# A decoder layer on one core: the front in three units (row 0, row 1, rows 2 and 3) and the expert FFN as a list of items over tiles

## The chip, the core and the metric

One core of one Trainium2 chip runs the whole kernel. The metric is the device time in microseconds. Before the change it is 187.64 us (median of 3 runs, 187.41 to 187.78).

## What is computed

Four rows (batch 4) of 256 positions, width 128. Three sublayers, each followed by a residual sum and a layernorm. The reference, cut to what matters:

```python
def bitlinear(x, w):      # activations rounded to 8 bits, weights to -1, 0, 1
    xn = x * rsqrt(mean(x * x) + eps); s = 127.0 / clip(max(abs(xn)), 1e-05)
    ws = 1.0 / clip(mean(abs(w)), 1e-05)
    return (clip(round(xn * s), -128, 127) / s) @ (clip(round(w * ws), -1, 1) / ws).T
# 1: gated linear recurrence, then a gated MLP of inner width 352
x = rmsnorm(h);  i = bitlinear(x, w_i);  f = lb + (1 - lb) * sigmoid(bitlinear(x, w_f))
o = scan(h_t = f_t * h_t-1 + swish(i_t) * (1 - f_t));  o = rmsnorm(o) * swish(bitlinear(x, w_g))
residual = bitlinear(o, w_o) + h
gate, y = split(bitlinear(rmsnorm(residual), w_gate));  out = residual + bitlinear(swish(gate) * y, w_down)
# 2: cross attention over the row's 256 context positions
scores = Q @ K.T * scale; scores = where(q >= pad & k >= pad, -1e13, scores); out = softmax(scores) @ V @ W.T + b
# 3: eight experts 128 -> 512 -> 128, two of them weighted per position
weights = softmax(masked top 2 of (x @ Wr + br));  h = gelu(x @ W1[e] + b1[e]);  out = sum_e weights[e] * (h @ W2[e] + b2[e])
```

## The kernel before

A tile is 128 positions of one row, so there are 8 tiles, 2 per row. The front (sublayers 1 and 2, and the router of 3) runs for two pairs of rows, k = 0 and k = 1, of 4 tiles each (`PAIR`, `PAIRS`, `PT = 4`). Its stages are named in `STAGES` (in_u ... bias2) and each engine has a function `ab(k, stage)` with its part of it. Most stages are a short exchange: TensorE multiplies or transposes into one of the PSUM banks A[k], B[k], ScalarE copies it out or applies a function, VectorE scales, takes peaks and quantises, GpSimd takes square roots as a power (`root`, `inverse_root`).

The FFN runs over pairs and experts. `fc1(k, e, c)` multiplies chunk c (128 of the 512 hidden columns) of expert e with the pair's 512 positions: three half-precision products (high x high, low x high, high x low) into bank H[n % 2]; ScalarE's `hidden` applies the gelu (line 738) into `hid`, which has two slots. `fc2(k, e, j)` multiplies tile j with the expert's second matrix into bank Y[n % 2], over 4 chunks. It has two forms: unsplit, in float32 (line 1503), for experts 0 to 3 of pair 0; and split (lines 1505 to 1507) for the rest, for which the hidden values are parted into a high half (`hidden_high`, on VectorE for pair 0, on ScalarE for pair 1) and a low half (`hidden_low`, on GpSimd for three chunks of four, on VectorE for one). VectorE's `combine` adds each tile times its gate to `acc` (line 1171), after bias2 has started it. `final` and `final_apply` are the last layernorm, and SP stores each row. The expert weights are parted likewise, once: `whigh` on ScalarE (line 618), `wlow` on VectorE (line 883), two experts each.

The order of the work is written out by hand, one list per engine (`ORDER`); every engine takes its list strictly in order and waits on semaphores. On TensorE the list holds `warm:n` as well, n matmuls on zeroes into bank Y[1] (line 1457), which compute nothing. fc1 of pair 0 begins after x2:0, and pair 1's stages from mlp_q on are strewn among pair 0's experts; those up to res run ahead of the FFN. The order of TensorE around that point:

```
... down:0 warm:26 x1:0 scores:0 warm:3 turn:0 attend:0 out_q:1 warm:13 res:1 warm:4 x2:0 warm:4
fc1:0:0:0 fc1:0:0:1 router:0 fc1:0:0:2 fc1:0:0:3 warm:1 fc1:0:1:0 ... fc2:0:0:3 ... bias2:0 mlp_q:1 ... gate0:1
... fc2:0:5:0 fc1:0:6:3 fc1:0:7:0 fc2:0:5:1 fc1:0:7:1 fc1:0:7:2 x2:1 fc1:0:7:3 ... fc1:1:0:0
```

Lines to follow: transposes of q, x1 and x2 are line 1288, the in-projection 1312, gates 1355 and 1357, scores 1382 (mask) and 1384, bias2 1427, exp 706, the scan 1004, x1 and x2 on VectorE 958, u of the stage o 1012.

## Time and profile before

| | before |
|---|---|
| median of 3 runs | 187.64 us |
| the profiled execution, its own time | 187.65 us |
| its span | 185.8 us |
| TensorE busy | 168.6 us (91%), 1460 matmuls |
| VectorE, ScalarE, GpSimd busy | 132.7 us (71%), 129.7 us (70%), 69.3 us (37%) |
| filler matmuls (line 1457) | 195, 37.4 us busy |
| gelus (line 738) | 64, 47.5 us busy |

The busy time of an engine is a share of the whole span, and says nothing of which half it lies in; the slices and the stretches do. Matmuls overlap, so their price is the distance from one start to the next and not their duration (0.38 us for 512 columns, 0.22 apart). The granted clock of TensorE is given as a share of full speed, 2.4 GHz. In the chain, each piece is what released the next one.

### The profile page before, as it was taken

Reading aid. Unit: us, or ns where it says so; the run is one execution under the profiler, and the core shown is the slowest. Engines: PE = TensorE matmul, PEld = TensorE weight load, DVE = VectorE, ACT = ScalarE, POOL = GpSimd, SP = SyncE. Lnnn points to the kernel's source line nnn. Section 1 sums busy time; section 2 is a strip of 40 time slices with the busy share of each in tenths; the row PEclk is TensorE's granted clock in tenths of the full one; section 3 lists DMA queues with packets and bytes.
Section 4 is the critical chain, followed back from the end, with each engine's and each line's share of the span. In section 5 each row is a group of like instructions: output and inputs, shape, how many; then the busy total and the mean of one; then the engine's idle time right before and its main releaser. Section 6 shows DMA issues by size and latency. Waiting matters only on the chain.

```text
span 185.8 us, 4076 instructions
## 1 busy us (share of the span) xinstructions
PE 168.6 (91%) x1460; PEld 120.5 (65%) x1462; DVE 132.7 (71%) x442; ACT 129.7 (70%) x301; POOL 69.3 (37%) x73
## 2 busy tenths in 40 slices
PE   4987988968999899999999999899999999999970
...
DMA  4999920000000000000000000000000000002001
...
DMA packets 11142, 7.17 MB, mean 39 GB/s; under 512 B 907, under 2 KB 10099, under 8 KB 11123
## 3 DMA queue, kind: packets, MB, share of 16 engines
...
## 4 chain that ended last, share of the span: by engine, by line
PE 57%; DVE 6%; ACT 5%; issue 3%; POOL 1%; POOLq 0%; DVEq 0%
PE Y L1503 8%; PE H L1473 8%; PE H L1477 7%; PE H L1474 7%; PE Y L1505 5%; PE Y L1506 5%; PE Y L1507 5%; PE B L1288 2%; ACT hid L738 1%; PE A L1427 1%; PE Y L1457 1%; ACT w_hi L618 1%; PE B L1384 1%; PE A L1384 1%; DVE peak_z L1060 1%
## 5 line engine op out<-in xcount | busy, mean ns | idle before, releaser
L738 ACT ACTIVATE hid<-H,b_T,w_in_scale 128x512 f32<-128x512 f32 x64 | 47.5, 773 | 13.4 <-PE H L1477 13.4
L574 POOL TENSOR_TENSOR wide<-hid,h_hi 128x512 f16<-128x512 f32 x34 | 40.8, 1220 | 28.5 <-ACT h_hi L745 14.8
L1457 PE MATMUL Y<-idle 128*128 128x384 bf16 x195 | 37.4, 344 | 2.4 <-POOL ident L513 2.4
L1505 PE MATMUL Y<-w_hi,h_hi 128*128 128x128 f16 x176 | 30.7, 219 | 0.0
L1507 PE MATMUL Y<-w_hi,wide 128*128 128x128 f16 x176 | 30.7, 219 | 0.0
L1506 PE MATMUL Y<-w_lo,h_hi 128*128 128x128 f16 x176 | 30.7, 219 | 0.0
L1457 PEld LDWEIGHTS Y<-idle 128*128 128x128 bf16 x195 | 20.0, 104 | 15.5 <-issue 2.9
L1473 PE MATMUL H<-x_hi,w_hi 128*128 128x512 f16 x64 | 24.3, 379 | 0.5 <-ACT hid L738 0.4
L1477 PE MATMUL H<-x_lo,w_hi 128*128 128x512 f16 x64 | 24.3, 379 | 0.0
L1474 PE MATMUL H<-x_hi,w_lo 128*128 128x512 f16 x64 | 24.2, 379 | 0.0
L1154 DVE TENSOR_TENSOR wide<-hid,h_hi 128x512 f16<-128x512 f32 x14 | 10.2, 738 | 18.5 <-ACT h_hi L745 18.5
L745 ACT ACTIVATE h_hi<-hid 128x512 f16<-128x512 f32 x32 | 18.8, 622 | 1.2 <-PE Y L1507 0.7
L1505 PEld LDWEIGHTS Y<-w_hi,h_hi 128*128 128x128 f16 x176 | 17.3, 98 | 2.5
L1506 PEld LDWEIGHTS Y<-w_lo,h_hi 128*128 128x128 f16 x176 | 17.2, 98 | 2.5
L1507 PEld LDWEIGHTS Y<-w_hi,wide 128*128 128x128 f16 x176 | 17.2, 98 | 0.0
L1503 PEld LDWEIGHTS Y<-w_sb,hid 128*128 128x128 f32 x128 | 15.5, 192 | 1.1 <-ACT hid L738 0.3
L1503 PE MATMUL Y<-w_sb,hid 128*128 128x128 f32 x128 | 15.8, 275 | 0.0
L1171 DVE SCALAR_TENSOR_TENSOR acc<-Y,gate_s,acc 128x128 f32<-128x128 f32 x44 | 12.4, 343 | 1.1 <-PE Y L1507 0.9
L1477 PEld LDWEIGHTS H<-x_lo,w_hi 128*128 128x128 f16 x64 | 6.2, 98 | 8.0 <-DVE x_lo L1110 0.5
L883 DVE SCALAR_TENSOR_TENSOR w_lo<-w_sb,w_up,w_hi 128x1024 f16<-128x1024 f32 x8 | 10.0, 1275 | 0.0
L529 POOL TENSOR_TENSOR rstd<-lnv,minus_half 128x4 f32<-128x4 f32 x4 | 4.0, 1009 | 16.0 <-DVE lnv L953 16.0
L1473 PEld LDWEIGHTS H<-x_hi,w_hi 128*128 128x128 f16 x64 | 6.3, 99 | 5.4 <-ACT hid L738 1.6
...
## 6 DMA issues: line engine op xcount, KB each, us to landing
...
```

The lines of the kernel that those rows point to most:

```text
L574: v.tensor_tensor(h_lo[:, slot, c, :], hid[:, e % 2, c, :], h_hi[:, slot, c, :], ALU.subtract).then_inc(h_lo_pool, 1)
L738: a.activation(hid[:, e % 2, c, :], H[n % HBANKS][:], ACT.Gelu, scale=w_in_scale[:, g, 0, l:l + 1], bias=b1_T[:, e * CHUNKS + c:e * CHUNKS ...
L745: a.activation(h_hi[:, split_number(k, e) % 2, c, :], hid[:, e % 2, c, :], ACT.Copy).then_inc(h_hi_act, 1)
L1171: v.scalar_tensor_tensor(acc[:, k, j, :], Y[n % YBANKS][:, j, :], gate[:, j, e:e + 1], acc[:, k, j, :], ALU.mult, ALU.add).then_inc(combin ...
L1457: t_.matmul(warm, idle[:, 0:P], idle[:, 0:(PT - 1) * P], start=True, stop=True)
L1473: t_.matmul(bank[:], w_hi[0][:, e, cols], hi, start=True, stop=False)
L1474: t_.matmul(bank[:], w_lo[0][:, e, cols], hi, start=False, stop=False)
L1477: t_.matmul(bank[:], w_hi[0][:, e, cols], lo, start=False, stop=True).then_inc(fc1_done, 1)
L1503: last = t_.matmul(bank, hid[:, e % 2, c, cols], w_sb[1][:, e, rows], start=(c == 0), stop=(c == CHUNKS - 1))
L1505: t_.matmul(bank, h_hi[:, slot, c, cols], w_hi[1][:, e, rows], start=(c == 0), stop=False)
L1506: t_.matmul(bank, h_hi[:, slot, c, cols], w_lo[1][:, e, rows], start=False, stop=False)
L1507: last = t_.matmul(bank, h_lo[:, slot, c, cols], w_hi[1][:, e, rows], start=False, stop=(c == CHUNKS - 1))
```

## The change

The front runs in three units in place of two: row 0 alone, row 1 alone, rows 2 and 3 (`UNIT_ROWS = (1, 1, 2)`, with `PT[k]` tiles, `TILE0[k]` the first). Tensors that were allocated per pair are now whole tensors over 8 tiles, of which a unit takes its part. x is loaded in three parts; the third goes out behind the first load of expert weights. The context stays in two loads and two halves.

The FFN is a list of 22 items (first tile, last tile, expert): experts 0 to 5 on row 0; 6 and 7 on rows 0 and 1; 0 to 5 on row 1; all eight on rows 2 and 3. Items over one row take products, gelus and halves of 256 columns in place of 512. Items 0 to 7 are unsplit, 8 to 21 split; the high half is on VectorE for items 8 to 13 and on ScalarE from 14 on.

Further: the copies of the turned ternary weights (`ternary_move`, `move_small`) go from VectorE to ScalarE; the context is transposed through bank H[0] in place of B[k]; the mask is made in one step (the square root of the large number in both factors) in place of two; row 2 and 3's bank A[0] and B[0] are those of row 0, so in_q:2 waits for acc_started of row 0 and in_deq:2 for its gwT_moved; row 1's second gate tile waits for the first, on one pair of banks; TensorE starts with four products on zeroes as soon as two constants are set, in place of waiting for the identity; 128 fillers in place of 195; and all four lists are new.

```diff
-PAIR, PAIRS, HBANKS, YBANKS = 2, BATCH // 2, 2, 2
+UNIT_ROWS = (1, 1, 2)
+UNITS, HBANKS, YBANKS, HID_SLOTS = len(UNIT_ROWS), 2, 2, 2
+SPLIT_FROM = 8
+EARLY = 6
+ITEMS = ([(0, 2, e) for e in range(EARLY)] + [(0, 4, e) for e in range(EARLY, EXPERTS)]
+         + [(2, 4, e) for e in range(EARLY)] + [(4, 8, e) for e in range(EXPERTS)])
 ORDER = {
     "PE": """
...
+        warm:30 means:0 warm:8 turn_w:0 warm:5 ctx:0 means:1 warm:2 in_q:0 in_deq:0 warm:3 if:0 ctx:1 warm:7 in_q:1
+        g:0 in_deq:1 turn_w:1 if:1 o:0 turn_small vw:0 gram:0 g:1 warm:3 out_q:0 warm:3 res:0 sum_w:0 vw:1 mlp_q:0
+        gate0:0 warm:5 gate1:0 o:1 gram:1 sum_w:1 warm:3 z_q0:0 z_q1:0 warm:4 down:0 warm:19 x1:0 scores:0 warm:8
+        turn:0 out_q:1 warm:3 res:1 attend:0 warm:19 x2:0 router:0 fc1:0:0 fc1:0:1 warm:6 mlp_q:1 fc1:0:2 gate0:1
+        fc1:0:3 fc1:1:0 turn_gates:0 fc1:1:1 fc1:1:2 gate1:1 fc1:1:3 bias2:0 in_deq:2 fc2:0:0 fc2:0:1 fc1:2:0
+        fc1:2:1 in_q:2 fc1:2:2 fc1:2:3 if:2 z_q0:1 z_q1:1 fc2:1:0 down:1 fc1:3:0 fc1:3:1 g:2 fc2:1:1 fc2:2:0 fc2:2:1
+        x1:1 fc1:3:2 scores:1 fc1:3:3 turn:1 fc1:4:0 fc1:4:1 attend:1 fc1:4:2 o:2 fc1:4:3 fc1:5:0 fc2:3:0 fc2:3:1
+        fc2:4:0 x2:1 fc1:5:1 fc1:5:2 fc2:4:1 fc1:5:3 fc1:6:0 router:1 out_q:2 fc1:6:1 res:2 fc1:6:2 fc1:6:3 fc2:5:0
+        fc2:5:1 fc1:7:0 turn_gates:1 fc1:7:1 fc1:7:2 fc2:6:0 fc2:6:1 mlp_q:2 bias2:1 gate0:2 gate1:2 fc1:7:3 fc2:6:2
+        gate2:2 fc2:6:3 fc1:8:0 gate3:2 fc2:7:0 fc2:7:1 fc2:7:2 fc1:8:1 fc1:8:2 fc1:8:3 fc2:7:3 z_q0:2 z_q1:2 z_q2:2
+        z_q3:2 fc1:9:0 down:2 fc1:9:1 fc1:9:2 fc1:9:3 fc2:8:0 fc1:10:0 fc1:10:1 fc1:10:2 fc2:8:1 fc1:10:3 fc1:11:0
+        x1:2 fc1:11:1 fc1:11:2 scores:2 fc2:9:0 fc2:9:1 turn:2 fc1:11:3 attend:2 fc1:12:0 fc1:12:1 fc2:10:0 fc1:12:2
+        fc1:12:3 fc1:13:0 fc1:13:1 fc2:10:1 fc1:13:2 fc1:13:3 x2:2 fc2:11:0 fc2:11:1 fc1:14:0 fc1:14:1 fc1:14:2
...
     "ACT": """
+        ... o:1 whigh:0:0 out_var:1 whigh:1:0 x1:0 whigh:1:1 whigh:1:2 softmax:0 turn:0 out_q:1
+        whigh:0:1 whigh:0:2 gelu_table res:1 mlp_var:1 x2:0 x2_t:0 gelu:0:0 router:0 gelu:0:1 mlp_q:1 gelu:0:2
+        gate0:1 gelu:0:3 gelu:1:0 gelu:1:1 turn_gates:0 gate1:1 gelu:1:2 gelu:1:3 zsq0:1 zsq1:1 whigh:0:3 in_deq:2
...
     "DVE": """
+        ... wlow:0:0 scores:0 out_q:1 wlow:1:0 res:1 turn:0 ln2:0 mlp_peak:1 x2:0 in_deq:2 mlp_var:1
+        x2_lo:0 router:0 mlp_q:1 weigh:0 gate0:1 wlow:0:1 gate1:1 zsq0:1 zsq1:1 z_var:1 wlow:0:2 bias2:0 combine:0
...
-        A = [pb(f"A{s}", [P, 512]) for s in range(PAIRS)]
+        A, B = A + A[0:1], B + B[0:1]
+        GATE_BANKS = (((A[0], B[0]), (H[0], H[1])), ((A[1], B[1]), (A[1], B[1])), ((A[0], B[0]), (A[1], B[1])))
...
                 elif stage == "in_q":
+                    if k == 2:
+                        pe.wait_ge(acc_started, 1)
                     transpose_tiles(A[k], q["in"][k], q_ready["in"], k).then_inc(qT_ready["in"], 1)
                 elif stage == "in_deq":
-                    pe.wait_ge(ctxT_moved, k + 1)
+                    if k == 2:
+                        pe.wait_ge(gwT_moved, 1)
...
-            def fc1(k, e, c):
+            def fc1(n, c):
+                t0, t1, e = ITEMS[n]
+                x_hi, x_lo = x2_hi[:, t0 * P:t1 * P], x2_lo[:, t0 * P:t1 * P]
...
+            for bank in A[:2] + B[:2]:
+                t_.matmul(bank[:], idle[:, 0:P], idle[:], start=True, stop=True)
```

## Rows read from the trace of the kernel before

**Rows 1.** Busy tenths in 40 slices of 4.65 us, page, part 2

```profile
PE   4987988968999899999999999899999999999970
...
DMA  4999920000000000000000000000000000002001
```

**Rows 2.** Stretches, all engines: length; busy us (instructions) each; granted clock; DMA share, GB/s

```profile
0.00:75.00 75.00, 65.06 (x444) 42.31 (x447) 57.30 (x207) 46.34 (x148) 19.51 (x30) 1.00 0.30 86
75.00:127.20 52.20, 50.98 (x392) 38.07 (x393) 42.77 (x131) 40.04 (x83) 15.99 (x14) 1.00 0.00 1
127.20:180.20 53.00, 52.40 (x627) 40.08 (x625) 29.70 (x94) 43.29 (x71) 32.40 (x28) 1.00 0.02 7
180.20:185.80 5.60, 0.19 (x4) 0.01 (x1) 2.91 (x12) 0.00 (x0) 1.42 (x2) 0.97 0.16 47
```

**Rows 3.** The same view for line 1457 alone, ahead of 75 us

```profile
0.00:75.00 75.00, 37.02 (x194) 19.85 (x194) 1.00 0.30 86
```

**Rows 4.** Chain that ended last: start us, duration us, engine, tile, line, count

```profile
63.39 0.11 PE A L1382
...
95.28 3.57 PE Y L1503 x32
...
169.64 0.22 PE H L1473
169.86 0.22 PE H L1474
...
176.78 0.06 PE Y L1505
```

**Rows 5.** TensorE by time (start us, duration us), then line 1457's durations in ns

```profile
16.60 0.92 PE L1288 MATMUL A<-ident,q_d 128*128 128x128 f32 x4
...
41.94 0.60 PE L1288 MATMUL B<-ident,q_d 128*128 128x128 f32 x4
...
73.10 1.10 PE L1288 MATMUL B<-ident,xt 128*128 128x128 f32 x4
...
74.98 0.38 PE L1473 MATMUL H<-x_hi,w_hi 128*128 128x512 f16 x1
...
89.06 0.66 PE L1288 MATMUL B<-ident,q_d 128*128 128x128 f32 x4
...
127.00 0.60 PE L1288 MATMUL B<-ident,xt 128*128 128x128 f32 x4
...
L1457 PE MATMUL Y<-idle x195: 322/326/527, 2.4 to 78.6; 128*128 128x384 bf16 x195
```

**Rows 6.** VectorE by time, stages scan, o, x1 and w_lo of the first pair

```profile
24.05 1.27 DVE L1004 TENSOR_TENSOR_SCAN deq_bc<-wide 128x256 f32<-128x256 f32 x2
...
27.35 0.69 DVE L1012 TENSOR_TENSOR u<-A,wide 128x512 f32<-128x512 f32 x1
...
60.48 1.12 DVE L958 TENSOR_SCALAR q_d<-u,mv,rstd 128x128 f32<-128x128 f32 x4 [1.12 <-POOL rstd L529]
...
66.95 1.26 DVE L883 SCALAR_TENSOR_TENSOR w_lo<-w_sb,w_up,w_hi 128x1024 f16<-128x1024 f32 x1
```

**Rows 7.** GpSimd by time, the power for 4 columns and for 2

```profile
51.44 1.01 POOL L525 TENSOR_TENSOR root_z<-var_z,half 128x4 f32<-128x4 f32 x1 [4.97 <-DVE var_z L902]
...
180.44 0.70 POOL L582 TENSOR_TENSOR frstd<-flnv,minus_half 128x2 f32<-128x2 f32 x1 [4.39 <-DVE flnv L1188]
```

**Rows 8.** ScalarE by time, w_hi, table loads, exp and gelu

```profile
67.83 2.17 ACT L618 ACTIVATE w_hi<-w_sb,w_up 128x1024 f16<-128x1024 f32 x2
...
113.53 1.28 ACT L706 ACT_TABLE_LOAD   x1
...
115.16 0.47 ACT L706 ACTIVATE prob<-A,negmax 128x256 f32<-128x256 f32 x1 [0.34 <-DVE negmax L1091]
...
117.28 1.28 ACT L738 ACT_TABLE_LOAD   x1
118.57 0.78 ACT L738 ACTIVATE hid<-H,b_T,w_in_scale 128x512 f32<-128x512 f32 x1
```

More of the change, by code:

```diff
@@ L32 @@
 NORM_GROUPS = 2
-PT = PAIR * TILES
+PT = tuple(rows * TILES for rows in UNIT_ROWS)
+TILE0 = tuple(row * TILES for row in ROW0)
+ALL_TILES = BATCH * TILES
+BLOCKS = 2 * LOADS // NORM_GROUPS
+ROWS, ROW_TILES = 2, 2 * TILES
 TERNARY = ((0, 1, 2, 3), (4, 5))
```

917 lines of the change are left out of this document (469 added, 448 removed), and 3 rows, old and new, of the table STAGES.

## The prediction, made before the changed kernel was run

> **What bounds the kernel now.** I read the busy slices first, then the stretches, then the order of work on TensorE. TensorE's slices show two halves [rows 1]: up to slice 16 (75 us) it has weaker slices, afterwards it stands at nine tenths or more but for one slice, until 180 us. The stretches say what that means [rows 2]. Ahead of 75 us TensorE's 65.06 us hold 37.02 us of L1457, matmuls on zeroes that compute nothing [rows 3]; real work fills less than half, and VectorE and ScalarE are busy for 57.3 and 46.3 of the 75 us [rows 2]. From 75.0 to 180.2 us it is busy 103.4 of 105.2 us, with one such filler. The reader is to see a front that is a chain of dependent small steps (a latency) and an FFN that is TensorE's own work (a throughput). The first expert product is at 74.98 us and the last ends at 180.2 [rows 2, 5]. The last 5.6 us are the closing layernorm and its store [rows 2].
>
> So span = start of the FFN (call it S, 75.0) + TensorE work after S + its stalls + 5.6. The profiled time, 187.65 us, is 1.85 above the span of 185.8 and 0.01 above the median; I keep 1.85.
>
> **TensorE's work after S.** Prices from the chain [rows 4]: one 128x512 product 0.22 us (0.216 from the starts 169.64 and 169.86), so a chunk of fc1 over 4 tiles is 3 x 0.216 = 0.65 us and an expert 2.6; an unsplit fc2 tile is 3.57 / 4 = 0.89 us; a split one 12 x 0.056 = 0.67 us. The change keeps the number of expert columns. Half-wide products take 0.11 us (L1382, 256 columns) [rows 4], half of 0.22, so narrow items cost TensorE nothing. What it adds behind S:
> - rows 2 and 3 now do in_deq to res there: 0.44 + 0.44 + 0.43 + 0.24 + 0.44 + 0.44 + 0.23 = 2.7 us (four transposes 0.44, the others in proportion);
> - row 1 does mlp_q to x2 there: before, the second pair paid about 9.4 us for these (transposes 0.45, gates 1.2, z_q 1.3, down 0.7, x1 0.45, scores 2.2, turn 0.9, attend 1.8, x2 0.45); half of it is 4.7;
> - 20 instead of 16 unsplit tile products: 4 x (0.89 - 0.67) = 0.9; and six fillers instead of one, 0.8.
> Together 9.1 us. If nothing else happened, S would have to fall by 9.1 us for a draw, to 65.9.
>
> **Where S goes.** The first unit is one row. Its steps shrink by kind: a VectorE operation over 512 columns is 0.69 us, a quartet of 128-wide ones 1.12 [rows 6], and both about halve; the scan of two rows (1.27) becomes one (0.63) [rows 6]; the power on GpSimd is 1.01 us for 4 columns and 0.70 for 2 [rows 7], and six of those lie on the chain. By landmarks, before -> expected:
> - input projection 19.5 -> 16.5: in_q:0 no longer stands behind mean_w:1 on VectorE, copies and quantising halve;
> - product u of "o" 27.35 [rows 6] -> 22.8: scan, sigmoids, swish and squares save 3, but the copies of the ternary weights (turn_w), 1.9 us of VectorE before, now stand on ScalarE ahead of the squares of o and give 1.5 back;
> - mlp_q transposes 41.9 [rows 5] -> 33.4: halves, two powers, and the masks, the sum of squares of the expert weights and vw, which VectorE still does between;
> - x1 60.5 [rows 6] -> 44.3: two gate tiles fewer (each about 1.1 of VectorE), half of z's squares, quantising and copies, half of down's pass (2.65 -> 1.45), three powers at 0.3;
> - first expert product 74.98 -> 57.0: 14.5 us become 12.7. The halves would give 4, but ScalarE has four w_hi copies (1.09 each) [rows 8], the gelu table and row 1's squares queued ahead of x2:0, and router:0 now stands in front of fc1:0:0 on TensorE.
> S = 57.0. Checks: VectorE's pieces in the new order up to x2_lo:0 add up to about 42 us; starting at 5 us with its 8 to 13 us of waiting (before: 57.3 busy of 70) this is 55 to 60. DMA was busy until about 24 us [rows 1]. The gram of the first weights moves from 34.8 to about 24 us and needs only half of the loads; x of rows 2 and 3 now goes out behind the first load and is wanted at about 22. Both I cost at nothing; without that cover they cost up to 2 us. Bounds for S: 54.5 and 61.
>
> **Whether TensorE can be kept full.** Here is the price of the change. Rows 2 and 3 now run their whole front behind S, and items 14 to 21 (half the FFN) wait for their x2. I follow that unit. in_deq:2 and in_q:2 on TensorE now wait for gwT_moved and acc_started of row 0 (they share banks A[0], B[0]); behind them stand fc1:2:2 and all later items. VectorE does bias2:0 behind two gate tiles and two w_lo copies (1.26 each [rows 6]), so in_q:2 comes at about S+10, with 8 to 9 us of work on TensorE until there. From in_q to mlp_q the first pair took 25.3 us (16.60 to 41.94) and from mlp_q to x2 31.2 (41.94 to 73.10), without gelus in between; the second pair took 37.9 for the latter (89.06 to 127.00) [rows 5], and there TensorE itself was full (50.98 of the 52.2 us from 75 to 127.2) [rows 2]. Now TensorE has only 27 us of work queued from mlp_q:2 to x2:2, so it isn't what stretches this; ScalarE and VectorE are. I take 27.5 and 32.5, nearer to the free rows than to the full one: x2:2 at S+70 = 127.0. TensorE's queued work up to there is fc1 20.8 + fc2 21.8 + stages 19.2 + filler 1.0 = 63 us, so some 7 us of stalls.
> Are the others too full for that? VectorE was busy 42.77 us and ScalarE 40.04 from 75 to 127.2 [rows 2]. Counting the new order from x2:0 to x2:2 (front of rows 2 and 3, row 1 from mlp_q, five w_lo copies, 26 combines, 16 half-wide high copies) I get about 60 us for each of 70, 85%, against 82% and 77% before. A gelu over 512 columns is 0.78 us and an exp over 256 is 0.47 [rows 8]; at that price 48 half-wide gelus cost 4 us more than 24 whole ones. This and two table switches are ScalarE's price.
>
> One row speaks against splitting the softmax into three: around the second pair's exps ScalarE loads a table of 1.28 us and loads back in 1.28, with the first gelu right behind [rows 8]. Two units now have exps behind S, so one pair of loads more: 2.6 us, in the 60 above. The Trainium skill (ScalarE: Activation LUTs, What ACT_TABLE_LOAD costs) puts a switch at 1283 ns plus a drain of 1380 ns, 2.66 us, and its rules say to group functions by table; by it the extra pair would cost 5.3. The trace agrees with the load and shows no second part here: after the load ending at 118.56 the gelu starts at 118.57.
>
> **Behind x2:2.** fc1 20.8, fc2 of items 11 to 21 (6 + 32 tiles) 25.3, router, turn_gates and bias2 2.4: 48.5 us; the wait for the last low half 0.6 as before, 0.7 of small waits while item 14 starts: 49.8. Before, the same stretch was 53.0 with 10 tiles left over from the pair before [rows 2].
>
> **Sum.** 57.0 + 70.0 + 49.8 + 5.6 = 182.4, + 1.85 = 184.2 us: 3.4 less than 187.65. The draw is at x2:2 = 187.65 - 57.25 = 130.4 us.
>
> **Rivals.**
> - *TensorE stays full.* The unit comes as fast as the free rows or faster (its stages over 512 columns are the same) and stalls stay near 1 us: 57 + 64 + 57.25 = 178.2. For it: the second pair never made TensorE wait over 1 us. Against: 27 us of queued work cannot cover the 31.2 us that mlp_q to x2 took unhindered. 14%.
> - *Rows 2 and 3 come late (slower).* Place: the two ranges in_q:2 to mlp_q:2 and mlp_q:2 to x2:2 on ScalarE and VectorE. If they stretch as the second pair's did, 25.3 x 37.9 / 31.2 = 31 and 38, x2:2 is at 57 + 10 + 31 + 38 = 136 and the time is 193.3; it decides from 130.4, that is from 3.4 us more than I take. For it: 85% load in three strict queues. Against: the stretch of before was TensorE's. 19%.
> - *The early start is not had.* The front is bound by fixed latencies and by ScalarE's queue, so that half tiles give little: S = 62, time 189.2. For it: the powers, the table load and the DMA at the head don't halve. 8%.
> - *The clock falls.* In every stretch to 180 us the granted clock was 1.00 [rows 2], the level of 2.4 GHz, and the filler matmuls were there. With 128 instead of 195 fillers and waits inside the FFN TensorE may fall to 1.2 GHz for a while: each 6 us at that level lose 3 us of work; once or twice, 187.2 to 190. The price is from the head of the kernel, where a filler lasted 527 ns against 326 at the median [rows 5], 0.2 us more on 0.16 of pitch. The Trainium skill (TensorE: Matmul & The Clock Gate, HAM oscillation) warns of this for idle gaps between bursts. By it a wait as long as I expect in one piece would do it; I expect pieces of 0.5 to 2 us, and before, gaps up to 1.6 us ahead of 75 us left the clock at 1.00. 5%.
> - *The forecast.* 181 to 187.2: 54%.
>
> **How the numbers follow.** A difference under 0.2% is about what a measurement of this kernel can't tell from none: 187.27 to 188.0. The forecast and the first rival are faster, and a few hundredths of the slow ones' low ends too: 0.69. Slower 0.25, the rest 0.06. Ends of the unknown costs: S 54.5 with 66 us gives 177.8; S 61 with 79 gives 197. With the chances above, 178.0 to 190.5 holds eight in ten.
>
> **What would show it.** First expert product at 57 (54.5 to 61); in_q:2 at S+10; mlp_q:2 at S+37; x2:2 at 127 (120 to 130 for faster); idle time of TensorE between S and x2:2 near 7 us, most of it behind gate3:2, released by ScalarE or VectorE; from x2:2 to the last product 49.8; 5.6 behind it; six table loads instead of four; granted clock 1.00 from 12 us on. The prediction is wrong if S is over 61, if x2:2 comes past 130, or if items 14 to 21 are held by the low halves on GpSimd.

## The result and the profile after

The changed kernel takes 195.98 us (median of 4 runs, 194.81 to 196.17), the kernel before 187.52 us beside it (4 runs, 187.17 to 187.78): the ratio is 1.044, 95% interval 1.040 to 1.048. It is 4.4% slower, where 184.2 us was forecast and a range of 178.0 to 190.5.

The profiled execution took 194.81 us with a span of 192.8. Its page has, in part 2, busy tenths in 40 slices of 4.82 us and TensorE's granted clock; the slices of before are [rows 1]:

```profile
PE   6989754959897999779989988998999999999970
...
PEclk9999995797999999969999999999999999999996
```

TensorE's slices have a hole at 24 to 34 us, a smaller one at 39 to 43 and two between 77 and 87, and the granted clock, 1.00 in every stretch of before up to its last product [rows 2], has a 5, a 7, another 7 and, in slice 18, a 6. The stretches, cut at the first expert product (S), at the transposes of x2:2 and at the last product, answer to [rows 2] (length; busy us and instructions of TensorE, its weight loads, VectorE, ScalarE and GpSimd; granted clock; DMA share and GB/s):

```profile
0.00:60.40 60.40, 47.01 (x313) 31.04 (x314) 43.17 (x181) 37.38 (x123) 19.68 (x35) 0.92 0.39 107
60.40:136.60 76.20, 69.83 (x570) 55.24 (x570) 62.66 (x221) 63.45 (x155) 22.16 (x26) 0.98 0.01 2
136.60:187.20 50.60, 49.77 (x578) 37.17 (x576) 33.28 (x91) 42.28 (x70) 32.98 (x30) 1.00 0.02 7
187.20:192.80 5.60, 0.10 (x2) 0.00 (x0) 2.81 (x12) 0.00 (x0) 1.42 (x2) 0.71 0.16 47
```

The FFN does begin 14.5 us earlier (60.4 instead of 75.0). Then TensorE needs 76.2 us to reach x2:2, and 50.6 behind it. TensorE by time (start us, duration us) gives the landmarks that answer to [rows 5]: in_q:0, the first input projection (if:0), the first expert product, in_q:2, mlp_q:2 and x2:2:

```profile
14.27 0.38 PE L1355 MATMUL A<-ident,q_d 128*128 128x128 f32 x2
...
15.66 0.27 PE L1387 MATMUL B<-qT_d,attn_T 128*128 128x256 bf16 x1
...
60.44 0.27 PE L1546 MATMUL H<-x_hi,w_hi 128*128 128x256 f16 x1
...
70.33 0.66 PE L1355 MATMUL A<-ident,q_d 128*128 128x128 f32 x4
...
103.52 0.44 PE L1355 MATMUL B<-ident,q_d 128*128 128x128 f32 x2 [0.22 <-DVE q_d L1005]
...
136.62 0.60 PE L1355 MATMUL B<-ident,xt 128*128 128x128 f32 x4
```

Set beside the forecast, the profiled time of 194.81 is off by 10.6 us, made up so: the first input projection (if:0) at 15.66 instead of 16.5, -0.8; from there to S 44.8 instead of 40.5, +4.3; in_q:2 at S+9.9 instead of S+10, -0.1; in_q:2 to mlp_q:2 33.2 instead of 27.5, +5.7; mlp_q:2 to x2:2 33.1 instead of 32.5, +0.6; behind x2:2 50.6 instead of 49.8, +0.8; the last 5.6 as forecast; 2.0 around the span instead of 1.85. Two terms carry it: if:0 to S, and in_q:2 to mlp_q:2.

What the clock did is read from short windows of the same view:

```profile
26.00:29.00 3.00, 0.63 (x5) 0.11 (x2) 2.50 (x9) 2.04 (x12) 0.83 (x1) 1.00 0.00 0
29.00:30.00 1.00, 0.00 (x0) 0.00 (x0) 0.89 (x6) 1.00 (x8) 0.06 (x1) 0.55 0.00 0
30.00:35.00 5.00, 2.95 (x13) 2.56 (x14) 4.29 (x17) 1.77 (x11) 3.07 (x4) 0.50 0.00 0
...
42.00:43.00 1.00, 1.00 (x9) 0.82 (x8) 0.93 (x10) 0.64 (x3) 0.00 (x0) 0.88 0.00 0
43.00:47.00 4.00, 4.00 (x20) 2.35 (x19) 2.86 (x15) 2.12 (x8) 1.39 (x2) 0.60 0.00 0
...
84.00:87.00 3.00, 3.00 (x15) 2.81 (x15) 0.82 (x4) 1.11 (x3) 1.27 (x1) 0.50 0.00 0
```

Three times it is at 0.50, the level of 1.2 GHz: from 29.1 to 35.7, from 42.8 to 46.2, and from about 84 to 87. What TensorE did ahead of each is in its rows; the bracket is the idle time before a row and what ended it:

```profile
26.34 0.28 PE L1410 MATMUL A<-attn_T,qT_d 128*128 128x128 bf16 x2
31.57 0.59 PE L1526 MATMUL Y<-w_sumsq,ones 128*128 128x4 f32 x2 [4.94 <-DVE w_sumsq L919]
32.02 2.05 PE L1466 MATMUL H<-xw_T,ctx_T 128*128 128x128 f32 x8
33.86 0.42 PE L1355 MATMUL B<-ident,q_d 128*128 128x128 f32 x1
```

```profile
81.15 0.89 PE L1473 MATMUL B<-ident,prob 128*128 128x128 f32 x4 [1.05 <-ACT prob L793]
83.97 2.08 PE L1483 MATMUL A<-vw,wide 128*128 128x128 f32 x8
```

The first fall comes inside a wait: sum_w:0 waits 4.94 us for VectorE's squares of the weights. Then vw:1 takes 2.05 us at the low clock, and mlp_q:0 stands behind it although its input was ready at 32.3. The second comes behind one: sum_w:1 waits 2.25 us for the same operation until 41.3, and the clock falls at 42.8, among fillers and short products. The third: 1.05 us ahead of turn:1 and 1.12 ahead of the next fc1, around row 1's exps and the two table loads on either side of them (at 78.98 and 81.57). VectorE's rows show why the first wait is so long, with the key masks (L870) and other small steps ahead of the squares (L917, L919):

```profile
28.30 1.14 DVE L870 TENSOR_SCALAR padded<-pos,pad_f 128x256 bf16<-128x256 f32 x4
...
30.11 0.69 DVE L917 TENSOR_TENSOR gram<-Y,ident 128x512 f32<-128x512 f32 x1
30.83 0.69 DVE L919 TENSOR_REDUCE w_sumsq<-gram 128x4 f32<-128x512 f32 x1
```

One more group, by line and form between S and x2:2 (busy us, mean ns | idle before, and its releasers):

```profile
L823 ACT ACTIVATE hid<-H,b_T,w_in_scale 128x256 f32<-128x256 f32 x47 | 25.0, 564 | 7.0 <-PE H L1551 6.0
...
L1546 PE MATMUL H<-x_hi,w_hi 128*128 128x256 f16 x48 | 13.4, 278 | 3.1 <-ACT hid L823 2.9
```

A half-wide gelu costs 0.56 us, not the 0.47 that I took from an exp.

### The profile page after: what moved, and what is told of

The parts are those of the page before. It is cut to its first block and busy times, and to the rows that moved or that the text cites. A ratio compares the mean times of both kernels' runs of the same rounds, so it can differ in the third digit from the quotient of the medians.

```text
span 192.8 us, 4272 instructions
## 1 busy us (share of the span) xinstructions
PE 166.7 (86%) x1457; PEld 123.5 (64%) x1457; DVE 141.9 (74%) x502; ACT 143.1 (74%) x347; POOL 76.2 (40%) x92
## 5 line engine op out<-in xcount | busy, mean ns | idle before, releaser
L823 ACT ACTIVATE hid<-H,b_T,w_in_scale 128x256 f32<-128x256 f32 (+1 forms) x88 | 55.2, 658 | 10.8 <-PE H L1551 9.5
L647 POOL TENSOR_TENSOR wide<-hid,h_hi 128x512 f16<-128x512 f32 (+1 forms) x41 | 39.9, 987 | 31.4 <-DVE h_hi L1221 20.2
L1546 PE MATMUL H<-x_hi,w_hi 128*128 128x256 f16 (+1 forms) x88 | 28.6, 325 | 3.9 <-ACT hid L823 3.8
L1551 PE MATMUL H<-x_lo,w_hi 128*128 128x256 f16 (+1 forms) x88 | 28.5, 324 | 0.0
L1547 PE MATMUL H<-x_hi,w_lo 128*128 128x256 f16 (+1 forms) x88 | 28.4, 323 | 0.0
L1532 PE MATMUL Y<-idle 128*128 128x384 bf16 x128 | 25.9, 350 | 0.0
L1228 DVE TENSOR_TENSOR wide<-hid,h_hi 128x512 f16<-128x512 f32 (+1 forms) x15 | 13.1, 881 | 12.2 <-ACT h_hi L831 12.0
L1575 PE MATMUL Y<-w_sb,hid 128*128 128x128 f32 x160 | 19.7, 275 | 0.0
L1532 PEld LDWEIGHTS Y<-idle 128*128 128x128 bf16 x128 | 13.5, 108 | 8.7 <-issue 2.7
L1546 PEld LDWEIGHTS H<-x_hi,w_hi 128*128 128x128 f16 x88 | 8.8, 100 | 10.9 <-ACT hid L823 9.1
L602 POOL TENSOR_TENSOR rstd<-lnv,minus_half 128x2 f32<-128x2 f32 (+1 forms) x6 | 4.8, 802 | 15.0 <-DVE lnv L1023 9.5
```

The source lines that it names most:

```text
L647: v.tensor_tensor(h_lo[:, n % 2, c, 0:cols], hid[:, n % 2, c, 0:cols], h_hi[:, n % 2, c, 0:cols], ALU.subtract).then_inc(h_lo_pool, 1)
L823: a.activation(hid[:, n % 2, c, 0:cols], H[c % HBANKS][:, 0:cols], ACT.Gelu, scale=w_in_scale[:, g, 0, l:l + 1], bias=b1_T[:, e * CHUNKS + ...
L1532: t_.matmul(warm, idle[:, 0:P], idle[:, 0:3 * P], start=True, stop=True)
L1546: t_.matmul(bank, w_hi[0][:, e, cols], x_hi, start=True, stop=False)
L1547: t_.matmul(bank, w_lo[0][:, e, cols], x_hi, start=False, stop=False)
L1551: t_.matmul(bank, w_hi[0][:, e, cols], x_lo, start=False, stop=True).then_inc(fc1_done, 1)
```

## The experiments

All times are medians with their range; each ratio is against the kernel before, measured beside it (187.36 to 187.87 us). Differences between versions are read from landmarks of the profiled runs too, counted from in_q:0, since the start of that step moves by up to 1.4 us from one execution to the next (13.94 to 15.37 us). The forecast has no in_q:0 but if:0, which stands 1.4 us behind it (15.66 and 14.27 in the kernel after); its 40.5 us from if:0 to S are 41.9 from in_q:0.

| kernel | time, us | ratio (95%) | in_q:0 to S | in_q:2 to mlp_q:2 | S to x2:2 |
|---|---|---|---|---|---|
| forecast | 184.2 | | 41.9 | 27.5 | 70.0 |
| after | 195.98 | 1.044 (1.040-1.048) | 46.2 | 33.2 | 76.2 |
| e1 front filled | 191.97 (191.77-192.26) | 1.024 (1.021-1.027) | 43.3 | 33.0 | 76.1 |
| e2 FFN filled | 193.21 (192.67-194.90) | 1.029 (1.025-1.034) | 45.6 | 31.8 | 75.9 |
| e3 both filled | 191.16 (190.68-193.06) | 1.021 (1.015-1.028) | 43.4 | 31.8 | 74.8 |
| e4 linear copy | 191.83 (191.21-192.40) | 1.023 (1.019-1.027) | 46.3 | 30.5 | 72.4 |
| e17 both filled, linear copy | 189.47 (188.64-189.63) | 1.010 (1.007-1.013) | 43.3 | 31.2 | 73.1 |
| e7 both filled, short gelus | 190.46 (190.16-192.54) | 1.016 (1.008-1.025) | 43.3 | 31.5 | 74.3 |
| e18 both filled, short w_lo | 190.75 (190.69-190.93) | 1.018 (1.015-1.021) | 43.3 | 31.8 | 74.7 |
| e5 both filled, copies moved | 192.32 (192.04-192.76) | 1.024 (1.018-1.030) | 43.3 | 33.7 | 76.7 |
| e9 both filled, scan first | 193.10 (192.70-194.87) | 1.031 (1.024-1.039) | 43.3 | 33.6 | 76.7 |
| e16 both filled, early in_q:2 | 196.14 (195.91-196.43) | 1.047 (1.044-1.049) | 44.4 | | 79.4 |

**The clock: e1, e2, e3.** Fillers, matmuls on zeroes that compute nothing, put where TensorE stood idle. e1:

```diff
-        ... warm:3 res:0 sum_w:0 vw:1 mlp_q:0
+        ... warm:3 res:0 warm:28 sum_w:0 vw:1 mlp_q:0
-        gate0:0 warm:5 gate1:0 o:1 gram:1 sum_w:1 warm:3 z_q0:0
+        gate0:0 warm:5 gate1:0 o:1 gram:1 warm:12 sum_w:1 warm:3 z_q0:0
```

> The kernel after the change, with 28 filler matmuls (0.16 us each) between res:0 and sum_w:0 and 12 between gram:1 and sum_w:1, where TensorE stood idle for 4.94 and 2.25 us; nothing else differs. Theory A (the idle stretches let the clock fall, and the front pays for it): granted clock 1.00 from 20 to 60 us, vw:1 in about 1.1 us instead of 2.05, mlp_q:0 at 32.9 instead of 33.86, x1:0 near 46.5 instead of 48.48, first expert product at 57.5 to 58.5 instead of 60.44, and the whole 2 to 3 us shorter than the kernel after the change (195.98): 193 to 194. Theory B (the front is set by the queues of VectorE and ScalarE, and the clock is beside the point): the clock is back, but the first expert product is at 60 and the time at 195.5 to 196.5.

Measured: 191.97, 4.0 us less than after (3.0 between the profiled runs). The granted clock is 1.00 from 26.6 to 60 us, vw:1 takes 1.14 us instead of 2.05, and S is 43.3 us behind in_q:0 instead of 46.2:

```profile
26.60:60.00 33.40, 29.82 (x214) 19.40 (x214) 28.36 (x122) 22.51 (x72) 11.86 (x14) 1.00 0.00 1
```

Theory A holds; the gain is 1 us more than the 2 to 3 it expected. The wait for the squares is still there; it is only filled. So these 2.8 us were the low clock's and not the wait's.

e2 does the same in the FFN. `spare` writes the half of a result bank that half-wide items leave free:

```diff
-        x1:1 fc1:3:2 scores:1 fc1:3:3 turn:1 fc1:4:0
+        x1:1 fc1:3:2 scores:1 fc1:3:3 spare:9 turn:1 spare:9 fc1:4:0
+            def spare(count):
+                for _ in range(count):
+                    t_.matmul(Y[1][:, 2:4, :].rearrange("p j d -> p (j d)"), idle[:, 0:P], idle[:, 0:2 * P],
+                              start=True, stop=True)
```

> The kernel after the change, with 9 filler matmuls of 256 columns (0.11 us each) ahead of turn:1 and 9 ahead of fc1:4:0, where TensorE waited 1.05 us for the exps and 1.12 us for the gelu behind the table load. Theory A: the granted clock stays at 1.00 from 80 to 90 us, attend:1 takes 1.1 us instead of 2.08, ScalarE's wait of 1.89 us ahead of the next gelu shrinks to under 1, and rows 2 and 3 reach x2 1 to 2 us earlier: 194 to 195. Theory B: TensorE has slack in this stretch, and the time is within 0.5 us of 195.98.

Measured: 193.21, 2.8 us less than after; in_q:2 to mlp_q:2 falls from 33.2 to 31.8. From 80 to 92 us the clock is at 1.00. Theory A holds, with 0.8 us more gain than it allowed. In the profiled run, the longest of the four at 194.9, it fell instead for a while from 60 us, behind a wait of 1.4 us ahead of router:0 (0.75 in the window 60:64), which the same wait in the kernel after (1.35 us) had not brought about. So fillers in one place don't settle the clock elsewhere. The mean granted clock of the four executions is 0.968 to 0.970, so it doesn't explain why this one is the longest.

> Both sets of fillers. Theory A: the two gains add up, granted clock 1.00 throughout to 185 us, time 191.5 to 193. Theory B: under 1 us of gain in all. Either way over 187.5: the clock explains at most half of the miss of 11.8 us against 184.2, and the rest is ScalarE's and VectorE's queues from in_q:2 to mlp_q:2 (33.2 us instead of the 27.5 forecast).

Measured: 191.16, 4.8 us less than after (4.2 from in_q:0 to x2:2 in the profiled runs), slightly better than expected; the two gains overlap and don't add up to 6.8. The clock is at 1.00 in every stretch up to the last product:

```profile
0.00:58.70 58.70, 51.56 (x353) 33.02 (x354) 42.98 (x181) 37.45 (x123) 19.69 (x35) 1.00 0.41 110
58.70:133.50 74.80, 70.37 (x589) 55.56 (x589) 62.71 (x221) 63.52 (x155) 22.11 (x26) 1.00 0.01 1
133.50:184.10 50.60, 49.76 (x578) 37.16 (x576) 33.29 (x91) 42.33 (x70) 32.99 (x30) 1.00 0.03 7
```

The kernel is still 2.1% slower than before. The clock is 4.8 of the 8.5 us that the change costs.

**The other way round: e8.** The kernel before without 63 of its 195 fillers:

```diff
-        gate3:0 warm:37 z_q0:0
+        gate3:0 z_q0:0
-        down:0 warm:26 x1:0
+        down:0 x1:0
```

> The kernel before the change, without its 37 fillers ahead of z_q0:0 and its 26 ahead of x1:0 (gaps of 6.2 and 4.4 us on TensorE in their place). Theory A: the clock falls to 1.2 GHz here too, in the stretch from 50 to 75 us, the first expert product comes at 76.5 to 78 instead of 74.98, and the kernel takes 189.5 to 191 instead of 187.5. Rival (the front waits for VectorE and ScalarE, and TensorE's few real products at the lower clock cost next to nothing): within 0.5 us of 187.5.

Measured: 191.56 us (189.98 to 193.95), ratio 1.017 (1.009 to 1.026), with the first expert product at 77.34, 61.9 us behind in_q:0 instead of 58.4. The view by time and the windows:

```profile
52.20 0.90 PE L1363 MATMUL A<-ident,wide 128*128 128x128 f32 x3 [6.25 <-DVE wide L1070]
...
61.67 1.24 PE L1288 MATMUL B<-ident,q_d 128*128 128x128 f32 x4 [4.28 <-DVE q_d L958]
```

```profile
50.00:54.00 4.00, 1.80 (x9) 1.78 (x10) 3.36 (x18) 1.74 (x3) 1.01 (x1) 0.50 0.00 0
...
62.00:66.00 4.00, 3.31 (x12) 2.14 (x12) 2.78 (x22) 2.67 (x3) 0.00 (x0) 0.50 0.00 0
```

Theory A holds here too, with 0.6 us more than its range: the fillers of the old front were worth some 4 us, 3.5 of them at the first expert product. The Trainium skill (TensorE: Matmul & The Clock Gate, HAM oscillation) says that TensorE falls back to half its clock when it idles between bursts; both traces agree. The Trainium skill (TensorE: Matmul & The Clock Gate, A second HAM failure mode) adds that frequent short idles between groups of matmuls do it too, and the third fall of the kernel after, behind gaps of 1.05 and 1.12 us, agrees with that.

**What ScalarE and VectorE carry: e4, e12, e17, e7, e18.** e4 takes the table loads away from between the gelus, in row 1 and in rows 2 and 3, whose attention becomes another function:

```diff
-  a.activation(prob[k][:, j, :], ..., ACT.Exp, bias=...
+  a.activation(prob[k][:, j, :], ..., ACT.Identity if k else ACT.Exp, bias=...
```

> The kernel after the change, with the exponential of the softmax of row 1 and of rows 2 and 3 replaced by a linear copy (scale, bias and row sum kept), so that ScalarE loads no table between gelus; these rows' attention is thereby another function, while the exp of row 0 stays. Four table loads of 1.28 us go: 5.1 us of ScalarE, 2.6 of them ahead of u of o of rows 2 and 3 and 2.6 ahead of their x2. Theory C (ScalarE's queue carries rows 2 and 3): x2:2 comes 3 to 5 us earlier than 136.62 and the time falls to 191 to 193; with no gap of over 1 us around turn:1 the clock stays up at 80 to 90 us too. Rival (the loads lie in ScalarE's slack): under 1 us of gain, over 195.

Measured: 191.83, 4.1 us less than after, as theory C expected. But the gaps around turn:1 went too, and with them the third fall of the clock (1.00 from 78 to 90 us). So e12 and e17 ask the question with the clock held up:

> Both sets of fillers (191.16 us) and the linear copy in place of the exps of row 1 and of rows 2 and 3 (no table loads between gelus; these rows' attention is another function), so that the price of the loads is read without a clock that falls with them. Alone the copy gave 4.1 us, with the clock up again behind S. Theory C, its loads on the chain of rows 2 and 3: 187.5 to 189, x2:2 at 71 to 72.5 us behind the first expert product instead of 74.8. If the 4.1 us of before were mostly the clock: 190 to 191.

Measured: 188.33, 191.37, 191.38 and 221.02 us, too far apart to choose between the two; the last, the profiled one, had a granted clock of 0.75 throughout. e17 is the same kernel once more:

> The same kernel as the run with both fillers and the linear copy in place of the exps, measured again, since three of its four executions were on a chip with a lower clock throughout. The one that was not gave 188.33 us. Theory C: 187.5 to 189, x2:2 at 71 to 72.5 us behind the first expert product. If the 4.1 us of the copy alone were mostly the clock: 190 to 191.

Measured: 189.47, 1.7 us less than e3; S to x2:2 is 73.1 instead of 74.8. That is between the two ranges, just past theory C's end (189) and its x2:2 (72.5): the loads do hold the chain, but four of 1.28 us, 5.1 us of ScalarE, cost only 1.7 us of time.

e7 takes 4.4 us from ScalarE's gelus (143.3 to 138.9 us busy up to 186 us):

```diff
+                if n >= 2 and cols == SEQ:
+                    cols = P
                 a.activation(hid[:, n % 2, c, 0:cols], H[c % HBANKS][:, 0:cols], ACT.Gelu, ...
```

> The kernel with both sets of fillers, in which every gelu of a half-wide item from the third item on computes only 128 of its 256 columns (the rest of the hidden tile keeps older values, so part of the expert's work is left out). It takes about 0.15 us from each of some 44 gelus, 6 to 7 us of ScalarE, all of it ahead of x2:2, and leaves every order as it is. Theory E (the half-wide gelus are what holds TensorE and ScalarE up to x2:2): S to x2:2 falls by 3 to 6 us, time 185.5 to 188. Theory D: TensorE's small waits for gelus go, but rows 2 and 3 wait for VectorE as before: 0.5 to 2 us, 189 to 190.7.

Measured: 190.46, 0.7 less than e3, with ranges that overlap; S to x2:2 is 74.3 instead of 74.8. Theory E falls, and the time is in the range of its rival, that these rows wait for VectorE.

e18 takes the load from VectorE:

```diff
+                cs = slice(0, HIDDEN) if n == 0 else slice(0, 64)
-                v.scalar_tensor_tensor(w_lo[m][:, es, :], w_sb[m][:, es, :], ...
+                v.scalar_tensor_tensor(w_lo[m][:, es, cs], w_sb[m][:, es, cs], ...
```

> The kernel with both sets of fillers (191.16 us), in which six of VectorE's eight w_lo copies compute 64 of 1024 columns (the products read w_hi in their place, so the low parts of six of eight experts' weights are wrong; TensorE's work is the same). It takes about 1.1 us from each of five copies that stand among the steps of rows 1 to 3 between S and out_q:2, some 5.5 us of VectorE, and leaves every order as it is; the short gelus took 4 us from ScalarE and gave 0.7. If VectorE's load is what stretches in_q:2 to mlp_q:2 (forecast 27.5, 31.75 with both fillers): 28.5 to 30 there, x2:2 at 71 to 72.5 us behind the first expert product, time 188 to 189.5. If it is the chain of small steps of two units that wait for each other in turn, whatever stands between them: 30.5 to 31.5, time 190.3 to 191.

Measured: 190.75, 0.4 less than e3. VectorE is busy 21.8 instead of 26.2 us from 60 to 90, and in_q:2 to mlp_q:2 stays at 31.8. The second reading holds: neither engine's load sets the pace of rows 2 and 3. The trace of e18 shows what took the place of the load. The product on GpSimd that the scan of rows 2 and 3 needs ends at 77.62 (76.11 + 1.51), but VectorE first waits for row 1's scores and row 1's exps, and the scan comes at 79.50:

```profile
76.11 1.51 POOL L616 TENSOR_TENSOR wide<-wide 128x512 f32<-128x512 f32 x1 [1.58 <-DVE wide L1063]
```

```profile
77.64 0.69 DVE L1165 TENSOR_REDUCE negmax<-A 128x2 f32<-128x512 f32 x1 [1.16 <-PE A L1461]
...
79.42 0.17 DVE L1169 RECIPROCAL rsum<-prob_sum 128x2 f32<-128x2 f32 x1 [0.31 <-ACT prob L793]
79.50 1.27 DVE L1078 TENSOR_TENSOR_SCAN deq_bc<-wide 128x256 f32<-128x256 f32 x2
```

**Moving work in the queues: e5, e6, e9, e10, e11.** All start from e3. e5 moves five weight copies out of the way of rows 2 and 3:

```diff
 ACT
-        zsq0:1 zsq1:1 whigh:0:3 in_deq:2 ... gelu:4:0 gelu:4:1 gelu:4:2
+        zsq0:1 zsq1:1 in_deq:2 ... gelu:4:0 gelu:4:1 whigh:0:3 gelu:4:2
 DVE
-        z_var:1 wlow:0:2 bias2:0 combine:0 z_inv:1 quant_z:1 wlow:0:3 if:2 down:1 combine:1 x1:1 wlow:1:1
-        swish:2 scores:1 combine:2 wlow:1:2 turn:1 scan:2 gain:2 ln2:1 o:2 out_peak:2 x2:1 out_var:2 x2_lo:1
+        z_var:1 bias2:0 combine:0 z_inv:1 quant_z:1 if:2 down:1 combine:1 x1:1 swish:2 wlow:0:2 scores:1
+        combine:2 turn:1 scan:2 gain:2 wlow:1:1 ln2:1 o:2 out_peak:2 x2:1 out_var:2 wlow:0:3 x2_lo:1
```

> The kernel of the run with both sets of fillers (191.16 us), with four of the copies that split the expert weights moved out of the way of rows 2 and 3: ScalarE's w_hi of the fourth load (1.1 us) from ahead of in_deq:2 to behind the seventeenth gelu, VectorE's three w_lo copies of 1.28 us that stand ahead of if:2 and of scan:2 behind the steps of these rows that they held, and the one ahead of bias2:0 (on which in_q:2 waits) behind swish:2. No work is added or removed. Theory D (rows 2 and 3 are late because single queues do other work ahead of their steps): in_q:2 to mlp_q:2 falls from 31.75 us to 28 to 29.5, x2:2 comes 3 to 5 us earlier against the first expert product (74.8 us in the run with both fillers), time 186.5 to 188.5. Rival (the queues are simply full, so what is moved away lands on the same chain later): under 1 us, 190 to 191.

Measured: 192.32, 1.2 us more than e3, in_q:2 to mlp_q:2 at 33.7. Theory D falls. The rival is right in kind (what was moved away lands on the chain later), but it had 190 to 191, so this order is worse than either said. e6, with in_q:2 two chunks earlier, gave 192.59 (191.91 to 194.93): no difference.

> As the run before it, and in_q:2 and if:2 of rows 2 and 3 stand two fc1 chunks earlier on TensorE, the copy of in_q:2 ahead of two gelus on ScalarE. Theory D: another 0.5 to 1 us, 186 to 188. Rival: no difference, since VectorE sets the pace of these rows (within 0.3 us of the run before it).

e9 puts the scan of rows 2 and 3 ahead of row 1's scores on VectorE, two w_lo copies behind them, and o:2 ahead of attend:1 (TensorE) and of two gelus (ScalarE):

```diff
 DVE
-        x1:1 wlow:1:1 swish:2 scores:1 combine:2 wlow:1:2 turn:1 scan:2 gain:2 ln2:1 o:2
+        x1:1 swish:2 scan:2 scores:1 gain:2 combine:2 turn:1 wlow:1:1 o:2
```

> The kernel with both sets of fillers (191.16 us), in which rows 2 and 3 no longer stand behind row 1's softmax: on VectorE the scan goes ahead of row 1's scores and turn (which wait for the table load and the exps), two w_lo copies go behind them, and o:2 goes ahead of attend:1 on TensorE and ahead of two gelus on ScalarE. No work is added or removed. Theory F (in the strict queues rows 2 and 3 wait for row 1's chain and its table load): in_q:2 to mlp_q:2 falls from 31.75 to about 30, x2:2 comes 1 to 2.5 us earlier against the first expert product, time 188.5 to 190.3. Rival G (what one unit gains the other loses: row 1's x2 comes later, fc1 of the seventh item waits for it, and TensorE is no further): within 0.5 us of 191.16.

Measured: 193.10, 1.9 us more than e3: worse than rival G said. In its trace the scan waits 1.23 us for GpSimd's swish product, the maximum of row 1's scores comes 1 us later for it (79.03 instead of 78.09), and x2:1 comes 1.7 us later (89.25 instead of 87.51, both with in_q:0 at 15.36). e10 reorders the front (the core of it; behind it attend:0 goes ahead of res:1, router:0 behind two fc1 chunks and two w_hi copies further back):

```diff
 PE
-        res:0 warm:28 sum_w:0 vw:1 mlp_q:0 gate0:0 warm:5 gate1:0
+        res:0 vw:1 warm:17 mlp_q:0 warm:2 gate0:0 sum_w:0 warm:4 gate1:0
 DVE
-        res:0 mlp_peak:0 key_masks mlp_var:0 gain:1 gram:0 mlp_q:0 total_w:0 in_var:2 scan:1 vw:1 gate0:0
+        res:0 mlp_peak:0 mlp_var:0 gain:1 mlp_q:0 gram:0 in_var:2 vw:1 total_w:0 scan:1 gate0:0
```

> The kernel with both sets of fillers, and its front put in another order: the sums of squares of the first weights and the key masks behind mlp_q:0 on VectorE (sum_w:0 behind gate0:0, vw:1 ahead of mlp_q:0 on TensorE), attend:0 ahead of res:1, the third w_hi copy out of ScalarE's queue ahead of x2:0, the fourth moved to behind a gelu of the fifth item, and router:0 behind the first two fc1 chunks. Expected by the pieces of the trace: mlp_q:0 1.2 us earlier, x2:0 another 0.5, first expert product another 1.0 to 1.7: it comes 3 us earlier (at 43.3 - 3 = 40 us behind in_q:0). If rows 2 and 3 follow (their in_q:2 waits for bias2:0 of row 0), time 188 to 189. Rival: the start is won, but up to x2:2 TensorE idles for most of it, time 190 to 191.

Measured: 195.19 us (194.71 to 195.90). mlp_q:0 does come 1.2 us earlier (17.4 instead of 18.6 behind in_q:0), as the pieces said, but x1:0 comes 1.3 us later (32.3 instead of 31.0) and S 1.0 later. Neither the forecast (188 to 189) nor its rival (190 to 191) had this, and why x1:0 comes late was not followed up. e11, both together, gave 196.28 (195.73 to 196.75), over both of its ranges too.

> Both reorderings. If each gives what it should, 186 to 187.5, a draw with the kernel before or slightly faster; if rows 2 and 3 stay late (rival G), 190.

**Starting rows 2 and 3 earlier: e13 to e16.** in_q:2 waits for row 0's banks until S+10, while fc2's two result banks lie idle:

```diff
+        IN_A, IN_B = A + [Y0], B + [Y[1][:].rearrange("p j d -> p (j d)")]
...
-                        pe.wait_ge(acc_started, 1)
-                    transpose_tiles(A[k], q["in"][k], ...
+                        pe.wait_ge(wtot_moved, NORM_GROUPS)
+                    transpose_tiles(IN_A[k], q["in"][k], ...
...
-        attend:0 warm:19 x2:0 router:0 fc1:0:0 fc1:0:1 warm:6 mlp_q:1
+        attend:0 warm:19 in_deq:2 in_q:2 x2:0 router:0 fc1:0:0 fc1:0:1 if:2 mlp_q:1
```

> Both sets of fillers, and the in-projection of rows 2 and 3 no longer waits for row 0's banks: in_deq:2, in_q:2 and if:2 write the two result banks of fc2, which lie idle until fc2:0:0, so that they run around the first expert product instead of 10 us behind it; sigmoids, g, swish, scan and o of these rows follow 4 to 7 us earlier in each queue, and one w copy behind them. Nothing is added. The steps from out_q:2 on keep their places among the FFN chunks. Theory H (rows 2 and 3 are late because they start 10 us behind S, held by bias2:0): o:2 at S+18 instead of S+25, x2:2 at S+71 to 73, time 188 to 189.8. Rival G (the queues of ScalarE and VectorE up to S+40 are full, and the gelus and row 1 lose what these rows gain): 190.5 to 192.

Measured: 199.54 us (199.18 to 200.08), outside both ranges. GpSimd's rows and VectorE's show the mistake in the order: the swish product stood behind row 1's rstd, the scan waited for it, and row 1's x1 stood behind the scan.

```profile
75.36 0.69 POOL L603 TENSOR_TENSOR rstd<-lnv,minus_half 128x2 f32<-128x2 f32 x1 [5.99 <-DVE lnv L1024]
76.02 1.27 POOL L617 TENSOR_TENSOR wide<-wide 128x512 f32<-128x512 f32 x1
```

```profile
77.39 1.27 DVE L1078 TENSOR_TENSOR_SCAN deq_bc<-wide 128x256 f32<-128x256 f32 x2 [1.59 <-POOL wide L617]
78.58 0.58 DVE L1029 TENSOR_SCALAR q_d<-u,mv,rstd 128x128 f32<-128x128 f32 x2
```

e14 and e15, which move all later steps two and three chunks ahead on top of that, took 216.25 and 217.50 us, where 186 to 192 was expected. In their traces TensorE has waits that e3 has not: 3.4 and 4.0 us in one piece for a low half on GpSimd, 2.7 and 3.4 for the gates of the router. Steps that stand ahead of their inputs hold what stands behind them; these two orders don't tell more.

> As the run before it, and every step of the front from out_q:2 to bias2:2 stands two fc1 chunks earlier among the FFN's work, on TensorE, ScalarE and VectorE alike. Theory H: x2:2 at S+69 to 71, 186.5 to 188.5. Rival G: 190 to 192.

> As the run before it, with three chunks instead of two. Theory H: x2:2 at S+68 to 70, 186 to 188, a draw with the kernel before or slightly faster. Rival G: 190 to 192, since the steps wait for their inputs and hold the FFN's chunks that now stand behind them.

e16 is e13 with the product ahead of row 1's rstd on GpSimd and the scan right behind it on VectorE:

```diff
 Pool
-        z_var:1 down:1 swish:2 gain:2 ln2:1
+        z_var:1 swish:2 down:1 gain:2 ln2:1
```

> The kernel with the early in-projection of rows 2 and 3 again (199.54 us). Its trace shows why it was slower: GpSimd's swish product of these rows stood behind row 1's rstd (down:1), so the scan waited for it until 77.4 us, with row 1's x1, scores and all gelus behind it; TensorE was busy 22.5 of 30 us from 60 to 90. Here swish:2 stands ahead of down:1 on GpSimd, the scan right behind it on VectorE, o:2 behind the softmax on ScalarE, and two weight copies lie behind z_var:2 and the first low half. Theory H: o:2 at about S+20 (25 in the run with both fillers), x1:1 no later than S+17.5, x2:2 at S+71 to 73, 188 to 190. Rival G (full queues): x1:1 or x2:1 over 1 us later than there, 190.5 to 193.

Measured: 196.14. Now the early start is real: o:2 is at 79.29, 20.8 us behind S, against 24.9 in e3. Rows of e16:

```profile
79.29 0.60 PE L1404 MATMUL A<-ident,deq_bc 128*128 128x128 f32 x4
...
84.68 1.16 PE L1485 MATMUL A<-vw,wide 128*128 128x128 f32 x8
...
93.41 0.63 PE L1355 MATMUL B<-ident,q_d 128*128 128x128 f32 x4
```

```profile
83.02 0.69 DVE L958 TENSOR_REDUCE peak_out<-u 128x4 f32<-128x512 f32 x1
83.63 1.28 DVE L953 SCALAR_TENSOR_TENSOR w_lo<-w_sb,w_up,w_hi 128x1024 f16<-128x1024 f32 x1
85.98 0.61 DVE L1175 SCALAR_TENSOR_TENSOR u<-A,rsum,q_d 128x128 f32<-128x128 f32 x2 [1.07 <-PE A L1485]
...
87.85 0.16 DVE L983 SCALAR_TENSOR_TENSOR var_out<-gss,tail_out 128x4 f32<-128x4 f32 x1
```

The 4.1 us are lost again by out_q:2, the row at 93.41: 34.9 us behind S instead of 31.9. VectorE's var_out (87.85) stands behind row 1's ln2 (L1175), which waits for attend:1 on TensorE (84.68), which waits for ScalarE's copies behind the table load. Rival G is right in kind: row 1's x1:1 is 18.8 us behind S instead of 17.2 in e3 and its x2:1 31.8 instead of 28.8, so what one unit gains the other loses. Its range (190.5 to 193) was passed by 3 us.

No version that was run beats the kernel before. The nearest that computes the same is e3, 2.1% slower.

## Why the prediction was wrong, step by step

**"In every stretch to 180 us the granted clock was 1.00 [rows 2], the level of 2.4 GHz, and the filler matmuls were there"; the rival "The clock falls" at 5%.** This step failed, and with 4.8 us it is one of the two large ones. The price was right: 187.2 to 190 against 184.2 was 3 to 5.8 us, and the runs show 4.8. The chance was not. I counted the fillers (128 instead of 195) and not the waits that they used to cover. One look at the new order of TensorE shows sum_w:0 right behind res:0 with no filler, and one at VectorE's shows key_masks, mlp_var, gain and two passes over 512 columns ahead of its input. In the trace after they, with row 0's own res and u, fill the 4.94 us; the order shows that a gap must be there.

**S = 57.0.** It was 60.4, inside its bounds (54.5 to 61). From if:0 the forecast had 40.5 us; 44.8 came, and 42.0 with the clock up. So 2.8 of 4.3 us are the clock's, 1.5 are the forecast's. if:0 itself was 0.8 us earlier than I took, which hid part of it. The pieces behind it with the clock up (e3): if:0 to mlp_q:0 17.2 instead of 16.9, mlp_q:0 to VectorE's x1 12.1 instead of 10.9, x1 to S 12.7 as forecast. What is missing is thus mostly in the gated MLP. I had its steps halve, while many of VectorE's take 0.15 to 0.2 us for 2 columns as for 4; that this is the 1.2 us was not tested.

**in_q:2 at S+10.** Right (S+9.9), and for the reason given: in e3 VectorE's bias2:0, which it waits for, ends at 68.57 and in_q:2 starts at 68.62.

**"I take 27.5 and 32.5, nearer to the free rows than to the full one."** The second was right (33.1). The first failed: 33.2 us, 31.8 with the clock up and 31.2 without table loads. My rival "Rows 2 and 3 come late" had 31 for this piece, and its x2:2 at 136 is what came (136.6), though with a later S and a shorter second piece than it said. It gave as cause that ScalarE and VectorE are 85% full. They nearly are (63.5 and 62.7 of 76.2 us, 83 and 82%), but e7 and e18 took 4.4 us from each and won 0.7 and 0.4 us. So the size of the piece was wrong, and the rival's cause too.

The landmarks say where in the piece the time goes. In the kernel before, out_q:0 and in e3 in_q:2, out_q:2 and mlp_q:2 are at:

```profile
31.90 0.83 PE L1288 MATMUL B<-ident,q_d 128*128 128x128 f32 x4 [0.92 <-DVE q_d L935]
```

```profile
68.62 0.65 PE L1355 MATMUL A<-ident,q_d 128*128 128x128 f32 x4
...
90.61 0.63 PE L1355 MATMUL B<-ident,q_d 128*128 128x128 f32 x4
...
100.37 0.66 PE L1355 MATMUL B<-ident,q_d 128*128 128x128 f32 x4 [0.21 <-DVE q_d L1005]
```

From in_q:2 to out_q:2 it is 22.0 us, where the first pair took 15.3 (16.60 to 31.90); from out_q:2 to mlp_q:2 it is 9.8, where the first pair took 10.0. All of the stretching is in the first part, and that is where row 1's chain (down to x2:1 at 87.51) runs in the same strict queues; in the second part there are gelus of both widths and row 1's router, and nothing is lost. What the runs leave is the interleaving of the two chains among the FFN's steps, each waiting for the other's last step: e18's rows show it at the scan and e16's at var_out. The rest is argued from what failed to help (loads taken away, copies moved, the start advanced by 4.1 us and lost by out_q:2). Two things stay open: no run left row 1's chain out, and the hand-written order itself could be better than any of those tried. And two chains are not enough for it: in the stretch of before that I took 25.3 us from, the second pair's in_q, if, g and o stood among the first pair's steps too. There were no gelus, combines and table loads between them there.

**"Stalls some 7 us" on 63 us of work.** The idle time was as forecast, 6.4 us (76.2 less 69.83 busy). The work was not: 69.8 us. Three products of a half-wide chunk stand 0.11 us apart and last 0.27:

```profile
131.51 0.27 PE L1547 MATMUL H<-x_hi,w_lo 128*128 128x256 f16 x1
131.62 0.27 PE L1551 MATMUL H<-x_lo,w_hi 128*128 128x256 f16 x1
131.85 0.28 PE L1546 MATMUL H<-x_hi,w_hi 128*128 128x256 f16 x1
```

The third pitch is 0.23, a wait of 0.12 us for a gelu that the profile counts as busy. By starts instead of durations, the 56 chunks of fc1 took 24.8 us of which 21.0 are products at full clock; the low clock accounts for some 1.2 of the rest. So the stalls were nearer 9 us than 7. The two errors stand inside S to x2:2 and change nothing in its sum, which the chain of rows 2 and 3 sets.

**Table loads.** Six as forecast, and the one extra pair on ScalarE's account was right (each 1.28 us, the next gelu right behind). What I missed is that TensorE stands still around them, twice for over 1 us, and that the clock fell there: the loads cost 1.7 us with the clock held up (e17) and 4.1 without (e4).

**The gelu at 0.47.** 0.56 (48 of them): 48 x 0.56 - 24 x 0.77 = 8.4 us of ScalarE, not 4. It cost little time (e7).

**Behind x2:2.** 50.6 instead of 49.8, the tail 5.6, and GpSimd's low halves held nothing. The draw at x2:2 = 130.4 stands within 0.5 us: with x2:2 at 133.5 in e3, 3.1 past it, the kernel is 3.6 us slower than the one before.

In sum, with the clock held up and four table loads gone (which the forecast had in it) the profiled execution of e17 took 189.62 us against 184.2: S 1.5, in_q:2 to mlp_q:2 3.7, behind x2:2 0.8, less 0.1 ahead of in_q:2 and 0.5 in mlp_q:2 to x2:2.
